# Two attention layers in one kernel: a third pair of score banks, sums of four tiles, and a last block in halves

## What was changed

There are three parts and one shift. From the first step whose scores are issued behind the last row tile (`THREE_FROM`), `mx` serves as a third double bank for the scores, taken in turn with the two others. For groups from step 42 on, one reduction of VectorE sums the four tiles of two neighbouring pairs straight from `e1` into `s4`, and GpSimd leaves those pairs out. The last block goes from the copy of its sums to its output in two halves of 256 queries, each step of both halves one behind the other. The row tiles of layer 1 begin and end sooner in `WROWS`, the last ones by two steps. The new named constants for plan slots hold the values of before, and the wait for stacked keys is for the part that is read.

```diff
@@ -61,7 +61,10 @@
-WROWS = ((0, 9), (9, 23), (23, 41))
+WROWS = ((0, 9), (8, 22), (22, 39))
+OWN_AT, OTHER_AT, LAST_AT, LAST_STEPS = (2, 4, 8, 19), (0, 0, 1, 8), (12, 13, 13, 18), (2, 2, 2, 2, 2, 2)
+OWN_ROWS, OTHER_ROWS, FACTOR_AT = (11, 27), (7, 23), (16, 11)
+TAIL_AT = (0, 2, 4, 9), (1, 3, 4, 9)
 NW = KT // 2
@@ -99,7 +102,27 @@
 FIRST_SUMMED = ENDS[SECOND - 1] + 1
-DOUBLED = [group[2 * d - 2 * (len(group) // 3)] for group in WGROUPS for d in range(len(group) // 3)]
+QUAD_FROM, QUAD_EARLY = 42, 2
+
+
+def doubled_of(group):
+
+    starts = [group[2 * d - 2 * (len(group) // 3)] for d in range(len(group) // 3)]
+    if len(group) == 3 and group[0] >= QUAD_FROM and starts[0] % WRING == WRING - 1:
+        return [group[0]]
+    return starts
+
+
+DOUBLED = [w for group in WGROUPS for w in doubled_of(group)]
+FOURFOLD = [w for w in DOUBLED if w >= QUAD_FROM and w % WRING < WRING - 1]
+PAIRED = [w for w in range(NOWN * NW) if w not in FOURFOLD and w - 1 not in FOURFOLD]
+
+
+def paired(w):
+
+    return sum(v <= w for v in PAIRED)
+
+
@@ -246,10 +269,25 @@
         plan("wact", w, "take_sums1", unit)
-    for stage, after in (("turn_l", 0), ("spread_l", 2), ("widen0", 4), ("widen1", 9)):
+    for stage, after in zip(("turn_l", "spread_l", "widen0", "widen1"), TAIL_AT[0]):
         plan("wtensor", w + after, stage, unit)
-    for stage, after in (("invert_l", 1), ("normalise", 3), ("finish0", 4), ("finish1", 9)):
+    for stage, after in zip(("invert_l", "normalise", "finish0", "finish1"), TAIL_AT[1]):
         plan("wdve", w + after, stage, unit)
+
+
+THREE_FROM = max(w for w in range(NOWN * NW) if WROWS_AT[w]) + AHEAD + 1
+
+
+def buffer_of(w):
+
+    if w < THREE_FROM:
+        return w % 2
+    return (2, THREE_FROM % 2, 1 - THREE_FROM % 2)[(w - THREE_FROM) % 3]
+
+
+def before_in_buffer(w):
+
+    return max([v for v in range(w) if buffer_of(v) == buffer_of(w)], default=-1)
@@ -378,7 +416,7 @@
         acc, aux = rest[:, 0:1, :], rest[:, 1:2, :]
-        wide = [st, acc_own]
+        wide = [st, acc_own, mx]
         banks = [mx[:, 0, :], mx[:, 1, :], acc[:, 0, :], aux[:, 0, :]]
@@ -438,6 +476,16 @@
+        PARTS = 2
+        turn_to, spread_to = [mx[:, 1, :], st[:, 0, :]], [aux[:, 0, :], st[:, 1, :]]
+        widen_to = [[acc_own[:, 0, :], acc_own[:, 1, :]], [mx[:, 0, :], mx[:, 1, :]]]
+
+        def part_at(part):
+            return slice(part * QB // PARTS, (part + 1) * QB // PARTS)
+
+        def subs_of(part):
+            return range(part * SUB // PARTS, (part + 1) * SUB // PARTS)
+
         def lows(m):
@@ -475,11 +527,17 @@
             load_xt(3)
-            for i in range(NOWN):
+            for i in range(NOWN - 1):
                 for c in range(CT):
                     eng.wait_ge(o_ok, CT * i + c + 1)
                     eng.dma_start(out[c * P:(c + 1) * P, at(i)], y[:, c, :]).then_inc(out_done, 16)
-            eng.wait_ge(out_done, 16 * CT * NOWN)
+            first_col = (NOWN - 1) * QB
+            for part in range(PARTS):
+                cols = slice(first_col + part * QB // PARTS, first_col + (part + 1) * QB // PARTS)
+                for c in range(CT):
+                    eng.wait_ge(o_ok, CT * (NOWN - 1 + part) + c + 1)
+                    eng.dma_start(out[c * P:(c + 1) * P, cols], y[:, c, part_at(part)]).then_inc(out_done, 16)
+            eng.wait_ge(out_done, 16 * CT * (NOWN - 1 + PARTS))
@@ -563,12 +621,12 @@
-            for w in range(NOWN * NW):
+            for w in PAIRED:
                 eng.wait_ge(exp1_ok, w + 1)
-                if w >= SRING:
-                    eng.wait_ge(pv1_done, GROUP_OF[w - SRING] + 1)
-                    if w - SRING in DOUBLED or w - SRING - 1 in DOUBLED:
-                        eng.wait_ge(s4_ok, sum(d < w - SRING + 1 for d in DOUBLED))
+                for v in [v for v in PAIRED if v < w and v % SRING == w % SRING][-1:]:
+                    eng.wait_ge(pv1_done, GROUP_OF[v] + 1)
+                    if v in DOUBLED or v - 1 in DOUBLED:
+                        eng.wait_ge(s4_ok, sum(d < v + 1 for d in DOUBLED))
                 eng.tensor_tensor(s2[:, w % SRING, :], e1[:, w % WRING, 0:QB], e1[:, w % WRING, QB:2 * QB], ALU.add)\
@@ -756,11 +814,13 @@
                     eng.wait_ge(h_ok, NBLK - 1)
-                if w >= 2:
-                    eng.wait_ge(exp1_ok, w - 1)
+                if w == THREE_FROM:
+                    eng.wait_ge(rowmax_ok, len(ROWS))
+                elif before_in_buffer(w) >= 0:
+                    eng.wait_ge(exp1_ok, before_in_buffer(w) + 1)
                 for half in range(2):
                     j = 2 * pair + half
-                    mm = eng.matmul(wide[w % 2][:, half, :], ks1[0:KROWS, j * P:(j + 1) * P], qs[0:KROWS, at(i)],
+                    mm = eng.matmul(wide[buffer_of(w)][:, half, :], ks1[0:KROWS, j * P:(j + 1) * P], qs[0:KROWS, at(i)],
                                     start=True, stop=True)
@@ -780,7 +840,7 @@
                 pairs = [v for v in group if v not in DOUBLED and v - 1 not in DOUBLED]
-                sums = [(s2_ok, v + 1, s2[:, v % SRING, :]) for v in pairs]
+                sums = [(s2_ok, paired(v), s2[:, v % SRING, :]) for v in pairs]
                 sums += [(s4_ok, n + 1, s4[:, n % 2, :]) for n, v in enumerate(DOUBLED) if v in group]
@@ -824,10 +884,31 @@
-            def widen(unit, c, to=None):
-                if to is None:
-                    take_aux(o_ok, CT * (unit - LAYER1) + c + 1)
-                    to = aux[:, 0, :]
+            def turn_part(part):
+                eng.wait_ge(xs_ok, NOWN + part)
+                for s in subs_of(part):
+                    mm = eng.transpose(turn_to[part][:, s * D:(s + 1) * D], xs[XROWS:P, s * P:(s + 1) * P],
+                                       ident[XROWS:P, XROWS:P])
+                mm.then_inc(l_turned, 1)
+
+            def spread_part(part):
+                if part == 0:
+                    take_aux(x0_ok, NOWN)
+                eng.wait_ge(l_inv_ok, NOWN + part)
+                for s in subs_of(part):
+                    mm = eng.transpose(spread_to[part][0:XROWS, s * P:(s + 1) * P],
+                                       l_inv[:, s:s + 1].to_broadcast([P, XROWS]), ident[:, :])
+                mm.then_inc(l_psum, 1)
+
+            def widen_part(part):
+                eng.wait_ge(x0_ok, NOWN + part)
+                for c in range(CT):
+                    eng.matmul(widen_to[part][c][:, part_at(part)], w_o_sb[:, c * P:(c + 1) * P], x0n[:, part_at(part)],
+                               start=True, stop=True).then_inc(o_psum, 1)
+
+            def widen(unit, c):
+                take_aux(o_ok, CT * (unit - LAYER1) + c + 1)
+                to = aux[:, 0, :]
                 eng.wait_ge(x0_ok, unit - LAYER1 + 1)
@@ -911,11 +992,12 @@
                     sums1(w, rows[early_rows(w):])
-            last = LAYER1 + NOWN - 1
-            turn_l(last)
-            spread_l(last)
-            widen(last, 0)
-            widen(last, 1, mx[:, 0, :])
+            for part in range(PARTS):
+                turn_part(part)
+            for part in range(PARTS):
+                spread_part(part)
+            for part in range(PARTS):
+                widen_part(part)
@@ -998,8 +1080,9 @@
                     eng.wait_ge(pv1_done, GROUP_OF[w - WRING] + 1)
-                    eng.wait_ge(s2_ok, w - WRING + 1)
-                eng.activation(e1[:, w % WRING, :], wide[w % 2][:, :, :], ACT.Exp).then_inc(exp1_ok, 1)
+                    if w - WRING in PAIRED:
+                        eng.wait_ge(s2_ok, paired(w - WRING))
+                eng.activation(e1[:, w % WRING, :], wide[buffer_of(w)][:, :, :], ACT.Exp).then_inc(exp1_ok, 1)
@@ -1061,7 +1144,10 @@
                         stages[stage](unit)
-            take_sums1(LAYER1 + NOWN - 1)
+            eng.wait_ge(pv1_done, BLOCK_SUMMED[NOWN - 1])
+            eng.wait_ge(x0_ok, NOWN - 1)
+            for part in range(PARTS):
+                eng.activation(xs[:, part_at(part)], acc[:, 0, part_at(part)], ACT.Copy).then_inc(xs_ok, 1)
@@ -1193,11 +1279,19 @@
                 n = DOUBLED.index(w)
-                eng.wait_ge(s2_ok, w + 2)
+                eng.wait_ge(s2_ok, paired(w + 1))
                 if n >= 2:
                     eng.wait_ge(pv1_done, GROUP_OF[DOUBLED[n - 2]] + 1)
                 eng.tensor_tensor(s4[:, n % 2, :], s2[:, w % SRING, :], s2[:, (w + 1) % SRING, :], ALU.add)\
                    .then_inc(s4_ok, 1)
+
+            def four_to_one(w):
+                n = DOUBLED.index(w)
+                eng.wait_ge(exp1_ok, w + 2)
+                eng.wait_ge(pv1_done, GROUP_OF[DOUBLED[n - 2]] + 1)
+                slot = w % WRING
+                eng.tensor_reduce(s4[:, n % 2, :], e1[:, slot:slot + 2, :].rearrange("p s (h q) -> p q (s h)", h=2), AX.X,
+                                  ALU.add).then_inc(s4_ok, 1)
@@ -1223,12 +1317,34 @@
-            def finish(unit, c, of=None):
+            def invert_part(part):
```

(59 more changed lines are left out.)

## The computation

```python
# layer 0; b = 4, c = 256, n = 64 * 64, query and key depth 32
xf = x.reshape(b, c, n)
q = jnp.einsum('dc,bcn->bdn', q_weight, xf)
k = jnp.einsum('dc,bcn->bdn', k_weight, xf)
v = jnp.einsum('oc,bcn->bon', v_weight, xf)
attn = jax.nn.softmax(jnp.einsum('bdi,bdj->bij', q, k), axis=-1)
x = gamma[0] * jnp.einsum('bcj,bij->bci', v, attn) + xf
# layer 1, depth 32 for f, g and h
f = jnp.einsum('bcn,oc->bon', x, wf) + bf[:, None]
g = jnp.einsum('bcn,oc->bon', x, wg) + bg[:, None]
h = jnp.einsum('bcn,oc->bon', x, wh) + bh[:, None]
attn = jax.nn.softmax(jnp.einsum('bcq,bck->bqk', f, g), axis=-1)
x0 = jnp.einsum('bck,bqk->bcq', h, attn)
out = (jnp.einsum('bcn,oc->bon', x0, wv) + bv[:, None]) * gamma1[0] + x
```

## Baseline

| | us |
|---|---|
| median of three runs | 618.3 (615.85 to 631.72) |
| profiled execution | 619.16 |
| its span, slowest core (core 2) | 617.4 |
| spans of all cores | 612.1 to 617.4 |
| TensorE busy, whole span | 585.5 (95%) |
| VectorE, ScalarE, GpSimd busy | 460.4, 459.2, 423.4 |
| 570 to 600 us: TensorE, VectorE, ScalarE, GpSimd busy | 27.28, 12.98, 18.60, 24.04 of 30 |
| 600 to 617 us: TensorE busy, granted clock | 11.54 of 17, 0.84 |

### Its profile

How to read it: one execution, slowest core, us unless ns; L and a number is a source line. 1 busy time by engine, 2 the same in 40 slices (tenths; PEclk the granted TensorE clock), 3 DMA queues, 4 the chain that set the end, 5 groups by cost and what they waited for, 6 DMA issues and landing times.

```text
span 617.4 us, 7855 instructions; the slowest of 8 cores (612.1 to 617.4 us)
## 1 busy us (share of the span) xinstructions
PE 585.5 (95%) x2540; PEld 391.5 (63%) x2540; DVE 460.4 (75%) x761; ACT 459.2 (74%) x993; POOL 423.4 (69%) x347
## 2 busy tenths in 40 slices
PE   8999999999989999998999999899989999999896
PEld 3677677677757777776777777678647444444331
DVE  2888987887797798579778788579767776877433
ACT  2887899999789999889989977866646453445561
POOL 4576989973669597779888855764738545557692
PEclk9999999999999999999999999999998998999998
DMA  8920000000000000000000000000000000000001
GB/s 218 306 84 1 0 1 1 1 1 1 0 1 1 2 1 1 0 2 0 1 1 1 0 2 0 1 1 2 0 1 0 1 1 2 17 18 18 17 18 51
DMA packets 5032, 11.93 MB, mean 19 GB/s; under 512 B 800, under 2 KB 1152, under 8 KB 4480
## 3 DMA queue, kind: packets, MB, share of 16 engines
q1 hardware_dynamic: 4992, 11.44, 6.1%
HBM read 9.34 MB, written 2.10 MB: 19 GB/s over the span
## 4 chain that ended last, share of the span: by engine, by line
PE 73%; DVE 14%; ACT 6%; issue 4%; DMA 1%; SPq 0%; ACTq 0%; DVEq 0%
PE mx L638 12%; PE acc_own L690 8%; PE acc_own L691 7%; PE st L670 7%; PE acc_own L692 7%; PE rest L788 7%; DVE negmax L1106 7%; PE rest L708 4%; PE rest L709 4%; PE st L763 3%; PE acc_own L763 2%; ACT mx L941 2%; DVE p_hi L1141 2%; PE rest L717 2%; ACT e_t L976 1%
## 5 line engine op out<-in xcount | busy, mean ns | idle before, releaser
L563 POOL TENSOR_TENSOR p_lo<-e_t,p_hi 128x512 fp32r<-128x512 f32 x215 | 280.8, 1325 | 116.3 <-DVE p_hi L1141 76.0
L1106 DVE TENSOR_REDUCE negmax<-mx 128x1 f32<-128x512 f32 (+1 forms) x350 | 240.2, 699 | 96.9 <-PE mx L638 92.3
L941 ACT ACTIVATE mx<-mx,negmax 128x512 f32<-128x512 f32 (+1 forms) x222 | 151.8, 684 | 34.6 <-DVE negmax L1106 33.0
L976 ACT ACTIVATE e_t<-st 128x512 f32<-128x512 f32 x256 | 154.1, 603 | 30.5 <-PE st L670 29.9
L638 PE MATMUL mx<-k_stack,q_stack 96*128 96x512 f32 x342 | 142.1, 431 | 9.2 <-ACT mx L941 6.1
L572 POOL TENSOR_TENSOR s<-e 128x512 f32<-128x512 f32 x64 | 83.7, 1339 | 47.1 <-PE rest L794 46.9
L690 PE MATMUL acc_own<-p_hi,xt_hi 128*128 128x512 f32 x256 | 106.8, 417 | 1.0 <-DVE y L1164 1.0
L1141 DVE TENSOR_REDUCE p_hi<-e_t 128x512 fp32r<-128x512 f32 x150 | 101.5, 677 | 5.7 <-ACT e_t L976 5.3
L670 PE MATMUL st<-q_stack,k_stack 98*128 98x512 f32 x256 | 103.3, 406 | 1.6 <-ACT e_t L976 1.4
L691 PE MATMUL acc_own<-p_hi,xt_lo 128*128 128x512 f32 x256 | 101.0, 394 | 0.0
L638 PEld LDWEIGHTS mx<-k_stack,q_stack 96*128 96x128 f32 x342 | 64.5, 192 | 57.3 <-ACT mx L941 20.4
(11 more groups left out here) (145 smaller groups left out, 665.1 us busy)
## 6 DMA issues: line engine op xcount, KB each, us to landing
xt_raw<-in_xt SPq DMA_DIRECT2D x4, 1024.0 KB, 17.4
x_own<-in_x SPq DMA_DIRECT2D x4, 512.0 KB, 10.1
x_oth<-in_x SPq DMA_DIRECT2D x4, 512.0 KB, 11.8
out<-y SPq DMA_DIRECT2D x8, 256.0 KB, 2.5
w_vn_sb<-in_w_vn SPq DMA_DIRECT2D x1, 256.0 KB, 6.2
w_v_sb<-in_w_v SPq DMA_DIRECT2D x1, 256.0 KB, 14.5
w_all_sb<-in_w_all SPq DMA_DIRECT2D x1, 224.0 KB, 3.8
w_fgh_sb<-in_w_fgh SPq DMA_DIRECT2D x1, 96.0 KB, 9.4
```

What stands on the lines that cost most here:

```text
L563: eng.tensor_tensor(p_lo[:, t % RING, :], e_t[:, t % RING, :], p_hi[:, t % RING, :].bitcast(F32), ALU.subtract).then_inc(lo_ok["pool"], 1)
L941: eng.activation(row_bank(k), row_bank(k), ACT.Exp, bias=negmax[:, kind, s, c:c + 1], accum_out=lpart[:, kind, s, c:c + 1]).then_inc(rowsu ...
L976: eng.activation(e_t[:, t % RING, :], st[:, t % 2, :], ACT.Exp).then_inc(exp_ok, 1)
L1106: eng.tensor_reduce(negmax[:, maxima_of(unit), s, c:c + 1], row_bank(k), AX.X if unit != NOWN else AX.XY, ALU.max, negate=True)\
```

## Timing with the edit

About level: a run takes 0.46% less time than it did.

The kernel after takes 615.4 us (median of 15 runs, 612.98 at the least) against 618.3 us. The ratio to the kernel before is 0.9954, with a 95% interval of 0.9943 to 0.9964: 0.46% faster, some 2.9 us, and outside the range of 606.5 to 614.5 us. The ratio leaves out the executions in which the cores of a die ran clearly longer at a lower granted clock, 2 of the 15 after and 3 of 15 before.

What follows compares the result with a forecast made beforehand. The prediction took the stage behind the last row tile to be bound by the loop of two score buffers, with GpSimd close behind. Its terms, 5 + 0.8 + 1 + 0.8 = 7.6 us, gave 610.7 us, range 606.5 to 614.5 us.

Steps and rivals of the forecast that it cites:

- The 5 us of the stage: Behind the last row tile: a three-pair group falls from 5.29 to 4.5 us, about 5 us over 20 pairs.
- the premise that nothing is saturated in this stage: Behind the last row tile: no engine is full; the loop of two score buffers bounds, GpSimd close behind.
- one addition in three: Behind the last row tile: VectorE's sums cut GpSimd's additions from 4.17 to 1.39 us a group.
- The price of the sum of four tiles: VectorE behind the last row tile: a reduction of 2,048 columns costs at most 2.74 us, and its doubling goes.
- the way to a loss: Seven late strided reductions well over 2.74 us, TensorE waiting over 1 us in each, denser rows stalling VectorE: about 621 us.
- The last group: Near the end: TensorE's wait of 0.80 us for GpSimd goes, 0.8 us gained.
- The rows two steps sooner: Row tiles of layer 1: the same reductions, moved sooner and denser, save perhaps 0.8 us.
- The last block in halves: From the last copy of the sums to the end, 9.7 us: halves overlap some steps, 1 us less.

## Afterwards

### Why the prediction was wrong

The direction was right and the size was not: 7.6 us were forecast and 2.9 us measured (ratio 0.9954, 0.9943 to 0.9964). The main cause is that the largest term, 5 us for the third score bank together with the sums of four tiles in the stage behind the last row tile, was worth 1.6 us there, and that the stage then gave 1.6 us back in its last group, where the forecast had a gain of 0.8 us. TensorE's waits for a score bank came to 1.5 us in the whole stage, and TensorE was already busy for 27.28 us of 30 in it.

**The 5 us of the stage.** The forecast took a stretch of 5.29 us for a group of three pairs, found 0.65 us of waiting for a score bank in it, expected 4.5 us, and multiplied by the six to seven groups behind the last row tile. Both readings fail. Four pairs of scores lie in that stretch of the kernel before (core 2), so that it was 1.32 us a pair and not 1.76:

```profile
580.00 0.73 PE L763 MATMUL acc_own<-q_stack,k_stack 98*128 98x512 f32 x2
580.57 0.63 PE L763 MATMUL st<-q_stack,k_stack 98*128 98x512 f32 x2
581.85 0.72 PE L763 MATMUL acc_own<-q_stack,k_stack 98*128 98x512 f32 x2 [0.65 <-ACT e L1002]
582.76 0.73 PE L763 MATMUL st<-q_stack,k_stack 98*128 98x512 f32 x2 [0.20 <-ACT e L1002]
```

And the waits are not in every group. The waits of TensorE in the kernel before, on core 6 from 547 to 611 us (us in total, times, longest), show it:

```profile
PE rest L832 <- DVE x0n L1223: 1.8, 2, 0.9
PE acc_own L763 <- ACT e L1002: 1.3, 2, 0.7
...
PE st L763 <- ACT q_stack L959: 0.7, 1, 0.7
...
PE rest L650 <- DVE y L1231: 0.4, 1, 0.4
PE st L763 <- ACT e L1002: 0.2, 1, 0.2
```

The waits for an exponential, `e`, to free a bank come to 1.5 us in three places. The forecast began from the premise that nothing is saturated in this stage, and that premise failed as well: in the kernel before, TensorE was busy 27.28 us of the 30 from 570 to 600 us (core 2, with modelled ends of matmuls), which left some 2.7 us, and not 5. The third bank brought about what the waits came to. Counted from VectorE's last addition of layer 0's output, the last exponential ended, without sums of four tiles, at 149.0 us with two banks and at 147.3 with three where the rows came sooner, and at 149.9 and 148.1 where they did not (the first of these two without the halves, which come later): 1.7 and 1.8 us. The agreement with 1.5 us is in part chance, as the waits do not add up to the gain: with the sooner rows they fall from 1.9 to 0.2 us, and the third bank brings a new one of 0.8 us, which the forecast put at nothing. Pair 44, the first to use `mx` for scores, has to wait for the last row maximum (after the change, core 6):

```profile
568.46 0.73 PE L823 MATMUL mx<-q_stack,k_stack 98*128 98x512 f32 x2 [0.78 <-DVE negmax L1192]
```

After the change TensorE is busy 28.99 of the 30 us from 570 to 600 us on core 6:

```profile
570.00:600.00 30.00, 28.99 (x183) 11.79 (x182) 27.47 (x12) 19.93 (x22) 10.08 (x8) 1.00 0.07 27
```

The columns are the stretch, its length, and the busy time of TensorE, its weight load, VectorE, ScalarE and GpSimd, then the clock, the transfers' share and GB/s. With three banks TensorE is the engine that the stage goes by, at the full granted clock of 1.00, which is 2.4 GHz.

**GpSimd, relieved for nothing.** The forecast held that GpSimd's additions, 4.17 us for three pairs, stand close behind and that one addition in three is worth having. With three banks and no sum of four tiles the last exponential ended at 147.3 us, with seven sums at 147.4; with two banks and the new rows it was 149.0 without and 148.9 with them. The sums bring nothing in the stage.

**The price of the sum of four tiles.** The forecast bounded it by 2.74 us, four times the 0.686 us of a reduction over 512 columns. It takes 3.84 us, 1.4 times that. The reductions of the bound read neighbouring elements of PSUM; this one reads its four addends 512 elements apart in SBUF. That the source is SBUF is not enough to explain it, since VectorE's reductions `p_hi<-e_t`, which read 512 neighbouring elements of SBUF, take 0.677 us each. So the row chosen for the bound was of another access pattern, and the stride is the likely cause, though not shown. The Trainium skill, Vector Engine (DVE) Microarchitecture Reference, 5.2 Measured stream behaviour on trn2, states for a bitwise program with two sources 1.73 ns per column when one source hops 4 KiB at each element, against 1.054 when all are contiguous, and also that an operation whose one stream alternates between two regions 16 KiB apart ran at the full rate. The trace's 1.88 ns per element (3,841 / 2,048), with hops of 2 KiB, lies near the first, 9% above it; no run here changed the pattern. The forecast had named a reduction well over its bound as the way to a loss, with TensorE waiting in each of seven groups. The price came true, the wait in the last group alone.

**The last group.** The forecast had TensorE's wait of 0.80 us for GpSimd, in the last group of the kernel before, go away, 0.8 us gained. Instead VectorE, busy 27.47 of 30 us, came late to the sum of pairs 61 and 62, and TensorE waited 1.45 us for it. From the last exponential to the copy of the sums it took 5.9 us instead of 4.33. With that one sum given back to GpSimd it took 3.9 us and the kernel 612.6 us, ratio 0.9917 (0.9887 to 0.9947), with all of them given back 5.03 us and 614.0 us, ratio 0.9931 (0.9909 to 0.9953). In the latter GpSimd was the late one, since with three banks the exponentials come faster than before: 0.7 us of the loss is the third bank's, and the sums add 0.9.

**The rows two steps sooner.** 0.8 us were forecast, by denser work of the same amount. The size was right: 0.9 us with two banks (149.9 to 149.0), and 0.8 with three (148.1 to 147.3). The mechanism was another. The denser rows delay the exponential of pair 44, by 1.4 us with two banks and by 2.4 us with three, where the new wait of pair 44 comes on top. The delay returns by pair 48, the first that needs the last block's maximum: its exponential starts 2.45 us behind that of pair 47 before and 0.92 us after. What the forecast did not see is that the sums of four tiles need the earlier rows. With the old steps and the sums, a sum of 3.71 us stood ahead of the output step that frees the bank in which that maximum is turned, TensorE waited 3.03 us, its granted clock then stood at 1.2 GHz for some 7 us on all eight cores, and the kernel took 622.0 us, 1.0063 of the time before. With the old steps and no sums it took 615.8 us.

**The last block in halves.** 1 us was forecast, 1.56 us measured: from the copy to the end of the span it takes 7.14 us instead of 8.70, and in every variant with halves 7.1 to 7.2 on nearly every core, 7.5 at the most. No run took the halves back, so this rests on these distances. The 9.7 us from which the forecast started are those of core 2, whose granted clock stood at 0.50 from 612 us on; six of the eight cores took 8.7 to 8.9. The mechanism held: the two halves overlap on TensorE and VectorE, which takes 4.58 instead of 5.80 us up to the last output sum, and the end of the transfers gives a further 0.3.

In sum, on cores whose clock fell only at 460 to 470 us: 0.9 for the rows, 1.7 for the bank, 1.6 for the halves, less 0.1 for the sums in the stage and 1.6 in the last group, which makes 2.5 us of the 162.9 us that the kernel took from the point of reference to its end.

### What to carry to other kernels

- A wait in one group of a loop is worth what the same wait comes to over the stage; ask the waits for the stage's total before multiplying, and the busy time for how much of the stage the busiest engine leaves open. And count the work between two marks of a timeline before calling it a period.
- Moving work from one engine to another pays only where the first one bounds. Here it filled a second engine whose short steps release banks, and the price came out at the two places where those steps are on the path: at the maximum of the last block, and in the last group. Taking back one of seven sums was worth 2.0 us in the last group.
- Price a strided reduction from a row with the same strides.

### What was not expected of the hardware

- A reduction of VectorE over four addends that lie 512 fp32 elements apart takes 3.75 to 3.91 us for 2,048 elements, 1.88 ns an element, in all seven of core 6 of the kernel after, whether GpSimd adds at the same time or not.
- GpSimd's and VectorE's two-input additions slow each other. A GpSimd addition takes 1.28 us on average beside the sums of four tiles, and 1.44 us beside VectorE's doublings (570 to 603 us, no sums of four); the doubling takes 1.23 us there and 0.68 us alone. The Trainium skill, SBUF — State Buffer, section SBUF: two separate sides, describes the pair of ports that the two share as "an **exclusive lock**, not a bandwidth split", which a VectorE operation with two SBUF inputs takes against a GpSimd operation that reads SBUF. The trace agrees in that the additions slow each other and the reduction, with one input, leaves GpSimd at its 1.28 us; whether one of the two engines stands still meanwhile, no run here shows.
- TensorE's granted clock falls in some executions in some cores, at different places. In the profiled execution after, it is 0.83 from 560 to 570 us on cores 0, 1, 2 and 4, some of the time at 1.2 GHz, right behind a wait of 0.85 us of TensorE for VectorE at 563 us (core 1). All eight cores have that wait, of 0.84 or 0.85 us, and on the other four the clock stays at 1.00, so the wait alone does not decide it. Cores 1 and 0 come to the last row maximum 119.5 us behind the point instead of 117.9. Core 2 of the kernel before took 124.2 us instead of 120.4 in the same way. With all of the change but the last sum of four tiles, which alters nothing at 560 us, no core fell there, and one of eight fell at 490 us besides the usual place. Over the eight profiled executions, one of each kernel, a fall at 560 to 570 us came only with the sooner rows (7 of 40 cores), and one at 500 to 520 us only with the old ones (5 of 24). So these falls come and go with the execution, and add up to 3.8 us to a core, more than the change is worth. Whether the change makes them more or less frequent stays open.
